# A decoder layer on one core: the order of VectorE in the attention batches, of the steps between attention and convolution, and of the products in every convolution head

## What was changed

The edit has four parts.

In an attention batch VectorE now updates the value scales and copies the first q and k bank after the skip sum and before the third maxima; the maximum of the rows two batches ahead moves to the end of the batch before, and the four small steps on it, with the second half of the layer norm's moments, move behind the last maxima.

Between attention and convolution the x1 transposes of the last but one sequence move from its batch into the epilogue, its skip products and its skip sum are placed later, and TensorE transposes the first tile of the last sequence's x1 before it projects the second tile.

`filter_head` now serves every head: all 18 products with the high part come before the 9 with the low part, as only the first head had it. The number of products is unchanged.

The two halves of the last skip term move from before head 0 is read out to after heads 0 and 7, on VectorE. GpSimd's add for heads from 8 on waits for both.

```diff
-    def begin(self, round_):
-        self.base, self.k = round_ * self.per, 0
+    def begin(self, round_, k=0):
+        self.base, self.k = round_ * self.per, k
...
 PROLOGUE = [("xqT", 0), ("rs", 0), ("qk", 0), ("qk", 1), ("qk", 2), ("v", 0), ("v", 1)]
-EPILOGUE = [("aT", 0), ("aT", 1), ("oqT", 0), ("proj", 0), ("oqT", 1), ("proj", 1), ("x1T", 0), ("x1T", 1)]
+EPILOGUE = [("x1T_before", 0), ("aT", 0), ("aT", 1), ("x1T_before", 1), ("oqT", 0), ("proj", 0), ("oqT", 1), ("x1T", 0),
+            ("proj", 1), ("x1T", 1)]
...
         first_order = work_order({}, {**FRONT, 2: FRONT[2] + [("sum", 1)]})
-        order, last_order = work_order(TAIL, FRONT) + LAST, work_order(TAIL, {}) + LAST
+        order, last_order = work_order(TAIL, FRONT) + LAST, work_order(TAIL, {})
...
-            def skip_term(j, w):
+            def skip_products(j, w, kind="x1T"):
                 for t in range(TB):
-                    pool.wait_ge(w_free[w.side("x1T", t)], w.after("x1T", t))
+                    pool.wait_ge(w_free[w.side(kind, t)], w.after(kind, t))
                 cols = ds(j * N, N)
...
+            def skip_spread(j):
+                cols = ds(j * N, N)
                 pool.wait_ge(wskip_ready, j + 1)
...
             with pool.Fori(2, B) as b:
-                skip_term(b - 2, work_banks(b - 1, False, False))
+                skip_products(b - 2, work_banks(b - 1, False, False))
+                skip_spread(b - 2)
                 root1(b - 1)
                 x1_store(b - 1)
-            skip_term(B - 2, work_banks(B - 1, False, True))
+            pool.wait_ge(oq_ready, B)
+            skip_products(B - 2, epilogue, "x1T_before")
...
-                    pool.wait_ge(skip_ready, B + 1)
+                    pool.wait_ge(skip_ready, B)
                 pool.wait_ge(red_ready, h + 1)
...
             build_kv(1, 1, False)
+            skip_spread(B - 2)
             low_part(1, 1)
...
             load_experts(w13, w13_t, 0, W13_EARLY, w13_in)
-            with pool.Fori(1, FH // 4 - 1) as r:
+            with pool.Fori(1, FH // 8) as r:
+                for hh in range(4):
+                    filter_step(r * 4 + hh, hh % 2, False)
+            pool.wait_ge(skip_ready, B + 1)
+            with pool.Fori(FH // 8, FH // 4 - 1) as r:
                 for hh in range(4):
...
-            def x1T_copy(j, t, w):
-                side = w.side("x1T", t)
+            def x1T_copy(j, t, w, kind="x1T"):
+                side = w.side(kind, t)
                 act.wait_ge(x1T_ready, j * TB + t + 1)
...
                         round_weights(3)
-                    if q == 3 and not first:
+                    if q == 3 and not first and not final:
                         for t in range(TB):
...
             attnT_copy(B - 1, 1)
+            for t in range(TB):
+                x1T_copy(B - 2, t, epilogue, "x1T_before")
...
         def _(dve):
-            fs = Steps(dve, fstep, 8)
+            fs = Steps(dve, fstep, 7)
...
                     dve.wait_ge(w_free[side], w.earlier(side))
-                return nc.vector.tensor_copy(vinv, xinv)
-            def front_scales(i, w):
+                nc.vector.tensor_copy(vinv, xinv)
+            def front_maxima(i):
                 fs.begin(i - 1)
-                fs.done(value_scales(w))
-                quantise_scales(x1[:, ds(i * TB, TB), :], xamax, xs, xinv, 0, fs)
+                fs.done(nc.vector.reduce_max(xamax, x1[:, ds(i * TB, TB), :], axis=AX.X, apply_absolute_value=True))
+            def front_scales(i):
+                fs.begin(i - 1, 1)
+                fs.wait()
+                fs.done(nc.vector.tensor_scalar(xamax, xamax, CLIP_EPS, None, ALU.max))
+                fs.wait()
+                fs.done(nc.vector.reciprocal(xs, xamax))
+                fs.done(nc.vector.tensor_scalar(xinv, xamax, wm127[:, 0:1], None, ALU.mult))
+                fs.wait()
+                fs.done(nc.vector.tensor_scalar(xs, xs, 127.0, None, ALU.mult))
...
+            def moments1(j):
                 ls.wait(dve_waited)
...
-            def batch(b, first, final, ahead=True, skips=True):
+            def batch(b, first, final, ahead=1, skips=True):
                 w = work_banks(b, first, final)
...
                     dve.wait_ge(x_rest, 16)
-                    front_scales(1, prologue)
+                    front_maxima(1)
+                    front_scales(1)
                     front_rows(1)
                     front_diag(1)
+                    front_maxima(2)
                 front_qk(b, 3, w)
...
                     attn_rows()
-                if not final:
-                    front_qk(b + 1, 0, w)
                 if skips:
                     skip_sum(b - 2)
-                if not final and ahead:
-                    front_scales(b + 2, w)
-                elif not final:
+                if not final:
                     value_scales(w)
+                    front_qk(b + 1, 0, w)
...
                 if not first:
+                    moments1(b - 1)
+                if not final:
+                    if ahead > 0:
+                        front_scales(b + 2)
+                    front_qk(b + 1, 2, w)
+                if not first:
                     normalise1_end(b - 1)
-                if not final:
-                    front_qk(b + 1, 2, w)
-                    if ahead:
-                        front_rows(b + 2)
-                        front_diag(b + 2)
+                if not final and ahead > 0:
+                    front_rows(b + 2)
+                    front_diag(b + 2)
+                    if ahead > 1:
+                        front_maxima(b + 3)
                 if first:
...
             nc.vector.tensor_tensor(kfl[:, :], kf[:, :], kfh[:, :].bitcast(F32), ALU.subtract).then_inc(kl_ready, 1)
-            batch(0, True, False, skips=False)
-            batch(1, False, False, skips=False)
-            with dve.Fori(2, B - 2) as b:
-                batch(b, False, False)
-            batch(B - 2, False, False, ahead=False)
+            batch(0, True, False, ahead=2, skips=False)
+            batch(1, False, False, ahead=2, skips=False)
+            with dve.Fori(2, B - 3) as b:
+                batch(b, False, False, ahead=2)
+            batch(B - 3, False, False, ahead=1)
+            batch(B - 2, False, False, ahead=0)
             batch(B - 1, False, True)
...
             tile_rows(0)
-            skip_sum(B - 2)
             tile_scales(1)
...
             build_first_kv()
+            skip_sum(B - 2)
             tile_normalise(1)
...
             low_parts(0, 0)
-            last_skip_term(0)
-            last_skip_term(1)
             low_parts(1, 1)
...
             reduce_filter(0, 0, True)
+            last_skip_term(0)
             reduce_filter(1, 1, True)
-            with dve.Fori(1, FH // 2 - 1) as r:
+            with dve.Fori(1, FH // 8) as r:
+                for s in range(2):
+                    reduce_filter(r * 2 + s, s, True)
+            last_skip_term(1)
+            with dve.Fori(FH // 8, FH // 2 - 1) as r:
                 for s in range(2):
...
-            def transpose_x1(j, t, w):
-                side = w.side("x1T", t)
-                pe.wait_ge(w_free[side], w.before("x1T", t))
+            def transpose_x1(j, t, w, kind="x1T"):
+                side = w.side(kind, t)
+                pe.wait_ge(w_free[side], w.before(kind, t))
                 for c in range(C):
...
                                 front_v(t, w)
-                        if not first:
+                        if not first and not final:
                             pe.wait_ge(xn_ready, b)
...
             batch(B - 1, False, True, work_banks(B - 2, False, False))
+            pe.wait_ge(xn_ready, B - 1)
+            transpose_x1(B - 2, 0, epilogue, "x1T_before")
             transpose_attn(B - 1, epilogue)
-            for t in range(TB):
-                pe.wait_ge(oq_ready, B + t)
-                transpose_oq(B - 1, t, epilogue)
-                project(t, epilogue)
+            transpose_x1(B - 2, 1, epilogue, "x1T_before")
+            pe.wait_ge(oq_ready, B)
+            transpose_oq(B - 1, 0, epilogue)
+            project(0, epilogue)
+            pe.wait_ge(oq_ready, B + 1)
+            transpose_oq(B - 1, 1, epilogue)
             pe.wait_ge(xn_ready, B)
...
-            def first_filter():
+            project(1, epilogue)
+            def filter_head(h, s, q, k, middle=None, late=None):
...
                 for low in (False, True):
-                    if low:
-                        pe.wait_ge(xn_ready, B + 1)
-                        transpose_x1(B - 1, 1, epilogue)
+                    if low and middle is not None:
+                        middle()
                     for lc, mc in terms:
...
                         if (lc, mc) == (0, 0):
-                            pe.wait_ge(kvl_dve if low else kvh_ready, 1)
+                            if low:
+                                pe.wait_ge(kvl_dve, h + 1)
```

(42 more changed lines are left out.)

## The program it belongs to

```
def bitlinear(x, w):                      # activations to 8 bits by row, weights to -1, 0, 1
    s = 127.0 / clip(max(abs(x), axis=-1), 1e-5); xq = clip(round(x * s), -128, 127) / s
    s = 1.0 / clip(mean(abs(w)), 1e-5);           wq = clip(round(w * s), -1, 1) / s
    return xq @ wq.T

def attention(x):                         # 16 heads of 32
    q, k, v = split(bitlinear(x, w_qkv))
    p = softmax(where(causal, q @ k.T / sqrt(32), -9e15))
    return bitlinear(p @ v, w_proj)

def convolution(x, ctx):                  # x as v, ctx as x1 and as x2; 32 heads of 8 channels
    kv = v[:, :, :, None, :] * x2[:, :, None, :, :]
    y = irfft(rfft(kv, n=2 * L) * rfft(k, n=2 * L))[..., :L]     # causal convolution along L = 512
    y = y + kv * skip
    return einsum('bhijl,bhil->bhjl', y, x1)

x = layernorm(x + attention(x))
x = layernorm(x + convolution(x, ctx))
x = layernorm(x + mixture_of_experts(x))  # 8 experts, 2 of them for each token, and a shared one
```

## Where the time went without the edit

| | |
|---|---|
| median of 3 executions | 745.51 us (743.27 to 747.69) |
| profiled execution, its own time | 745.21 us |
| its span | 743.5 us |
| busy: TensorE, VectorE, ScalarE, GpSimd | 627.4, 549.1, 400.4, 370.3 us |
| one attention batch, 168.5 to 199.0 us: length; busy TensorE, VectorE, ScalarE, GpSimd | 30.5; 25.5, 25.9, 25.9, 8.0 us |
| end of attention to second head, 268 to 307 us: length; busy TensorE, VectorE, ScalarE, GpSimd | 39.0; 16.6, 30.6, 9.8, 24.2 us |
| convolution heads 2 to 32, 307 to 520 us: length; busy TensorE, VectorE, ScalarE, GpSimd | 213.0; 213.0, 172.1, 49.2, 194.1 us |
| granted clock of TensorE in these three stretches | 0.94, 0.72, 0.99 |
| projection of the last tile on TensorE, in the epilogue | 1.89 us |

### Profiler output for the unedited kernel

One profiled execution on the slowest core, in us unless ns is written; L12 is line 12 of the kernel. 1 busy time (PEld: TensorE's weight loads), 2 busy tenths in 40 slices (PEclk: granted clock), 3 DMA queues, 4 the chain that ended last, 5 costly groups with the idle time before them and its releaser, 6 DMA issues.

```text
span 743.5 us, 13822 instructions
## 1 busy us (share of the span) xinstructions
PE 627.4 (84%) x4290; PEld 452.9 (61%) x4290; DVE 549.1 (74%) x1337; ACT 400.4 (54%) x1068; POOL 370.3 (50%) x300
## 2 busy tenths in 40 slices
PE   1767888788888856499999999999679999999980
PEld 0455566565666634377777777777568885555430
DVE  3768878888888767888877877878867645666385
ACT  4798888797899842122222222212436864577433
POOL 1000033121331345389999999999514644356433
PEclk9899999999999877799999999999998899999996
DMA  8999979999999140038322123122109511554383
GB/s 340 358 281 287 277 181 151 154 170 140 166 146 154 50 156 1 0 101 176 91 91 100 63 83 108 63 71 79 63 4 197 142 51 64 167 168 151 105 290 130
DMA packets 68891, 103.55 MB, mean 139 GB/s; under 512 B 3888, under 2 KB 40752, under 8 KB 68336
## 3 DMA queue, kind: packets, MB, share of 16 engines
q1 hardware_dynamic: 58240, 83.73, 45.6%
q0 software_dynamic: 10608, 19.29, 11.2%
HBM read 91.94 MB, written 50.45 MB: 192 GB/s over the span
## 4 chain that ended last, share of the span: by engine, by line
PE 62%; DVE 22%; ACT 6%; issue 5%; DMA 3%; POOL 1%; SPq 0%; DVEq 0%; POOLq 0%; ACTq 0%
PE ps L1895 25%; PE ps L1966 5%; PE ps L2087 5%; DVE probs L1145 5%; PE ps L1899 3%; PE ps L1715 3%; PE ps L1672 3%; PE ps L2108 2%; PE ps L1706 2%; PE ps L1939 2%; ACT probs L769 2%; PE ps L1728 1%; PE ps L2131 1%; DVE small L1033 1%; DMA wstage<-wqkv_t 1%
## 5 line engine op out<-in xcount | busy, mean ns | idle before, releaser
L1895 PE MATMUL ps<-kvh,toep 128*128 128x512 f32 x558 | 186.6, 416 | 9.7 <-DVE kvl L1342 9.7
L883 ACT ACTIVATE kvh<-kv 128x1024 fp32r<-128x1024 f32 x64 | 54.2, 848 | 172.0 <-POOL kv L596 170.7
L596 POOL TENSOR_TENSOR kv<-x1T,ctxT 128x1024 f32 (+1 forms) x63 | 124.5, 1997 | 22.2 <-PE ps L1899 13.0
L1895 PEld LDWEIGHTS ps<-kvh,toep 128*128 128x128 f32 x558 | 105.8, 190 | 45.8 <-issue 24.2
L769 ACT ACTIVATE probs<-probs,small 128x128 f32<-128x128 f32 (+1 forms) x256 | 112.5, 445 | 13.1 <-DVE small L1145 13.1
L1895 PE MATMUL ps<-kvl,toep 128*128 128x512 f32 x279 | 110.1, 394 | 0.0
L1350 DVE TENSOR_TENSOR prod<-ps,ctxT 128x2048 f32<-128x2048 f32 x32 | 73.3, 2291 | 39.3 <-PE ps L1899 39.3
L1145 DVE CUSTOM_DVE_ANT_0 probs<-ps,maskb 128x128 f32<-128x128 f32 (+1 forms) x256 | 73.2, 351 | 24.2 <-PE ps L1706 23.1
L1360 DVE TENSOR_REDUCE red<-prod 128x256 f32<-128x2048 f32 x32 | 73.1, 2286 | 2.3
L1715 PE MATMUL ps<-ident,probs 128*128 128x128 f32 x384 | 59.7, 296 | 17.9 <-DVE qkT L1130 10.2
L605 POOL TENSOR_TENSOR kvl<-kv,kvh 128x512 fp32r<-128x512 f32 x32 | 62.8, 1963 | 6.5 <-ACT kvh L883 4.4
(11 more groups left out here) (212 smaller groups left out, 1251.1 us busy)
## 6 DMA issues: line engine op xcount, KB each, us to landing
slot_dram<-kpad SPq DMA_DIRECT2D x1, 17476.0 KB, 152.3
toep_dram<-k_dram SPq DMA_DIRECT2D x1, 16384.0 KB, 71.6
toep<-toep_dram SPq DMA_DIRECT2D x16, 1024.0 KB, 5.3
w<-w_t POOLq DMA_DIRECT2D x3, 2048.0 KB, 17.9
slot_x<-slot_dram SPq DMA_DIRECT2D x39, 128.5 KB, 2.1
ctxT<-ctx_t SPq DMA_DIRECT2D x1, 4096.0 KB, 30.0
yg<-y_dram SPq DMA_DIRECT2D x16, 256.0 KB, 3.7
out<-orow SPq DMA_DIRECT2D x16, 256.0 KB, 2.4
```

What stands on the lines that cost most here:

```text
L596: nc.gpsimd.tensor_tensor(kv[:, s, mc:mc + 2, :].rearrange("p c (b j i) -> p (c b) j i", b=B, i=FI), over_i(filter_cols(x1T, h)[:, rows, : ...
L883: nc.scalar.activation(kvh[:, s, mc, :], kv[:, s, mc, :], ACT.Copy).then_inc(kvh_ready, 1)
L1895: last = nc.tensor.matmul(bank(s * C + lc), toep[:, q, hh % 2, part, block_], moving[:, s, mc, :], start=mc == 0 and n == 0, stop=mc == lc ...
```

## Measured

Faster: a run takes 2.9% less time than it did.

The changed kernel takes 725.4 us (median of four executions), the kernel before took 744.39 us in the same comparison. One of the four, 745.16 us, was in a slower state at a lower granted clock and is left out of the ratio, which is 0.9713, with a 95% interval of 0.9671 to 0.9754. The profiled execution took 725.0 us, its span is 723.2 us against 743.5 us.

| stretch | before | after | gained |
|---|---|---|---|
| start to the end of the last attention product | 266.8 us | 249.8 us | 16.9 |
| from there to the first convolution product | 21.2 us | 15.3 us | 5.9 |
| all 32 convolution heads | 241.3 us | 242.9 us | -1.7 |
| the mixture of experts | 214.2 us | 215.2 us | -1.0 |

What follows compares the result with a forecast made beforehand. The prediction held that instruction order, not work, cost time in attention, where three engines are nearly level. Gains 12.6 + 4.5 + 11.7 - 3 = 25.8 us, taken as 24, gave 721.5 us, range 714 to 732.

Steps and rivals of the forecast that it cites:

- The attention batch: Attention batches: moving scales and layer norm tail behind the maxima, with an earlier qkT copy, saves 1.8 us each, 12.6 us over seven.
- three moves: Attention batch: activation scales and layer norm tail go behind the maxima, qkT copy goes earlier; together 1.8 us a batch.
- Between attention and convolution: Epilogue: later skip products, x1 copies out of the attention copy's way, and first x1 tile transposed earlier save 4.5 us together.
- The second head: After the first convolution head: TensorE's 9.7 us wait for the low part goes, plus about 2 us of lower clock.
- The skip terms moved into the loop of heads: Convolution loop: two 6.8 us insertions, mostly bridged by two buffers and 1.2 us slack a head, give back 3 us, 4 at most.
- The rival, a slower pace by the new order of products: Convolution loop: high products first might cost 1 us a head (31 us), ending near 752 us; slower overall given 0.03.

## Looking back

### Why the prediction was right, and where its terms were wrong

The forecast was faster, 721.5 us in a range of 714 to 732, and 725.4 us was measured. The main cause of the gain is VectorE's order inside the attention batches: with only that order put back the kernel took 743.2 us, where the kernel before took 745.58 us beside it, and the changed one 725.4 us. The forecast was right in direction and range, but that its number came so near is luck, for two errors stood against each other: attention and the steps behind it gave 22.8 us where 17.1 were counted, and the convolution heads lost 1.7 us where a net 8.7 was counted as gain.

**The attention batch, counted at 1.8 us each and 12.6 us in all.** The mechanism was right: ScalarE's exponentials waited for row maxima and TensorE for a bank, and both waits went. The size was wrong: 16.9 us came off, and a batch in the middle of the loop went from 30.6 to 26.65 us. The estimate took VectorE's idle time of some 4 us and counted less than half of it. In fact the batch closed up until ScalarE was busy for 25.7 and VectorE for 25.2 of 26.7 us, so nearly all of it was to be had. The count of seven batches was wrong the other way. Counted from the first exponential of each of the eight, the first two gained nothing (the third began at 88.8 us, before at 87.7), the next four 2.3 to 5.1 us each, the last two 1.0 and 2.0 us. A small part went through TensorE's clock, which the forecast left out here. The middle batches had a granted clock of 0.92 to 0.95 before and, but for one at 0.94, of 1.00 now; with the old order put back one such batch ran at 1.00 and took 30.0 us against 30.5 at 0.95. That leaves 3.4 us a batch for the order itself.

**Which move of the batch did it.** The prediction named three moves, the activation scales and the tail of the layer norm that went behind the third maxima and the q and k copy that went earlier, and did not share the gain out among them. The scales, which stood right ahead of the maxima that ScalarE waited for, looked like the main one and were not. With the scales put back ahead of the maxima and the rest kept, the kernel took 727.4 us: 2 us lost. With the first q and k copy beside them put back ahead of the skip sum it took 737.3 us, 9.9 more. With the layer norm's moments and its second half put back too it took 743.2 us, 5.9 more. The copy waits for TensorE; ahead of the skip sum it made VectorE stand 1.66 us with ready work behind it, and the late skip sum let GpSimd's 1.97 us spread start over a small VectorE step, 0.95 instead of 0.17 us. The three are not shares that add up in any order. It seems that the scales could be put back cheaply only because the copy had made room for them, for with both back ScalarE's exponentials waited up to 2.8 us again instead of 0.8; the copy put back by itself was not run.

**Between attention and convolution, counted at 4.5 us.** 5.9 us came off, at the three places named. The quantisation took 0.49 instead of 1.89 us; ScalarE's copy of the last attention output began 0.1 us after its product instead of 2.1; the first x1 tile was copied 1.8 instead of 4.1 us after the start of the last tile's oq transposes. That is 1.4 + 2.0 + 2.3 = 5.7 us. No run undid these alone.

**The second head, counted at 11.7 us.** From the diagonal product of the first head to that of the second it took 19.4 us before and 7.0 after: 12.4 us, near the count.

**The skip terms moved into the loop of heads, counted at 3 us given back.** This step failed: 13.4 us were given back. The prediction set 2.3 + 2.3 + 1.2 = 5.8 us of VectorE (multiply, sum, low part) against 7.03 us of TensorE and read 1.2 us of slack into every head. The 1.2 us of the low part hold only while VectorE is on time. Once it is late, the low part starts beside GpSimd's kv product and takes 2.6 us, and 2.3 + 2.3 + 2.5 us is the pace of TensorE. Between the two terms VectorE then stayed 3.2 us behind, head after head. With the second half placed six heads later the low part was still at 2.5 to 2.6 us after eight heads, TensorE stopped for 3.8 us all the same, and the kernel took 724.3 us. With the two terms left out every head kept its 7.03 us, and from the second head to the last it took 212.55 us against 212.54 before. The delay ended with the longest stop: behind the second term the next head came only after 13.64 us, and from there VectorE was on time (0.15 us behind, low parts of 1.22 us). Timeline of the changed kernel, a head in which VectorE is late:

```profile
323.44 0.59 PE L1913 MATMUL ps<-kv,diag_t 128*128 128x512 f32 x1
...
324.32 4.85 POOL L602 TENSOR_TENSOR kv<-x1T,ctxT 128x1024 f32 x2
324.77 2.59 DVE L1374 TENSOR_TENSOR kvl<-kv,kvh 128x1024 fp32r<-128x1024 f32 x1
...
327.28 2.28 DVE L1382 TENSOR_TENSOR prod<-ps,ctxT 128x2048 f32<-128x2048 f32 x1
```

And a head of the kernel before, where VectorE is on time:

```profile
345.84 3.88 POOL L596 TENSOR_TENSOR kv<-x1T,ctxT 128x1024 f32 x2
349.59 1.24 DVE L1342 TENSOR_TENSOR kvl<-kv,kvh 128x1024 fp32r<-128x1024 f32 x1
```

On time, the low part begins when GpSimd's second product (to 349.72) all but ends. Late, it begins 0.45 us into the first one of the next pair. GpSimd's product alone takes 1.95 us, so it ends near 326.3, and 326.3 + 1.2 is 327.5, about where the low part ends; GpSimd's pair takes 4.85 instead of 3.88 us in return. The Trainium skill's page "SBUF — State Buffer", section "Who interferes with whom", says that a VectorE instruction with two SBUF inputs contends with a GpSimd instruction that reads SBUF, and that the port pair they share is an exclusive lock. The trace agrees: the low part ended at 327.36 us, 1.1 us after the first product. The low part reads kv and kvh; the multiply, which reads PSUM and one SBUF tile, stayed at 2.28 us in both kernels.

One low part was far longer, and it is the one that the second of the three stops waited for. Timeline of the changed kernel:

```profile
307.55 1.23 POOL L634 DMA_DIRECT2D w<-w_t  x1
308.08 5.67 DVE L1374 TENSOR_TENSOR kvl<-kv,kvh 128x1024 fp32r<-128x1024 f32 x1
308.80 3.86 POOL L602 TENSOR_TENSOR kv<-x1T,ctxT 128x1024 f32 x2
```

It began while GpSimd issued a transfer of expert weights and ended 1.1 us after both products that followed (312.66). TensorE waited 2.23 us for it, and the head was 2.5 us over its 7.03: a fifth of the 13.4 us. Low parts of 1.2 to 1.5 us stand at this head in the kernel before, with the terms left out, and with both terms in one piece ahead of the loop. Why this one let two products pass and not one, no run tests.

Swapping the low part with the sum in every head, with the same work, brought VectorE's delay from 3.2 us to between 0.9 and 2.2 us and the heads from 225.9 to 222.6 us, though the total, 723.9 us, can't be told from 725.4. It did not remove the stop at the second half, 2.98 us instead of 3.96. A term delays VectorE by 5.2 to 6.8 us here, and that is too long for two PSUM buffers: the multiply of a head must end within 7.03 us after that head, it takes 2.3 itself, and so VectorE may be at most 4.7 us late. In the changed kernel it was 7.0 us late when TensorE first stopped, for 2.31 us, and 3.2 us late in the heads without a stop.

**What moving the terms was worth.** Nothing that was measured. With both halves in one piece ahead of the first read out, but behind the second head's low part, the kernel took 721.3 us and the heads 220.5 us, 5.4 less than with the terms in the loop: one stop of 6.2 us cost less than three of 2.3, 2.2 and 4.0. The times themselves, 721.3 and 725.4 us, can't be told apart. It was the second head's low part, taken ahead of the terms, that freed the second head: it followed the first by 7.0 us in that run too.

**The rival, a slower pace by the new order of products.** It did not come: undisturbed heads took 7.03 us in both kernels. Whether the new order helped was not tried by itself.

### What to carry to other kernels

In a queue that runs in order, put an instruction whose input is there ahead of one that must wait for another engine, and look for which engine it releases in turn: one such swap was worth 10 us here, with the scales ahead of the maxima, while moving the scales themselves was worth 2 once the swap was made. Slack per round, read from a loop that runs on time, does not hold for one that is late; ask which instructions will then overlap, and whether they slow each other, before work is put into the loop. Where an insertion is longer than the buffers bridge, one stop in one place can be cheaper than several.

### What the runs showed of the hardware that was not expected

After a stop TensorE ran on at a lower granted clock, but not after every stop of the same length. In the changed kernel it fell to 0.77 over 289 to 296 us, beside a wait of 2.31 us, and to 0.67 over 345 to 352 us, beside one of 3.96; both are means over stretches in which it stood partly at its lower level of 1.2 GHz and partly at 2.4 GHz (1.00):

```profile
289.00:296.00 7.00, 4.69 (x14) 3.61 (x14) 6.96 (x4) 2.04 (x3) 6.55 (x5) 0.77 0.01 2
317.00:345.00 28.00, 28.00 (x117) 21.43 (x115) 27.73 (x13) 6.79 (x8) 27.11 (x16) 1.00 0.44 115
345.00:352.00 7.00, 3.04 (x8) 2.35 (x8) 6.78 (x5) 1.69 (x2) 5.83 (x4) 0.67 0.53 169
```

The 18 high products after the two waits took 6.01 and 6.78 us. In the run with the second half six heads later the same 18 took 4.38 us after a wait of 2.29 us:

```profile
293.90 4.38 PE L1911 MATMUL ps<-kvh,toep 128*128 128x512 f32 x18 [2.29 <-DVE prod L1382]
```

In the undisturbed heads of the changed kernel they take 4.69 us with what overlaps at their ends. So after a wait as long the same products took 1.3 us over that in one run and nothing in another. By the whole head, which was 11.24 us long in the one and 10.34 in the other, it is 0.9 us, since the other then waited 0.48 us for its low part. The cost of a stop is read from the lines behind it, not from its length.
